# The second half's minimum of 174 of 512 score rows started from a constant and joined by GpSimd

### What is the reference?

```python
def attn(x, w_in, b_in, w_out, b_out):      # x (16, 2048, 1024), 16 heads of 64
    x_proj = (x @ w_in.T + b_in).reshape(b, l, h, -1)
    q, k, v = jnp.split(x_proj, 3, axis=-1)
    att = jnp.einsum('blhd,bmhd->blmh', q, k) * scale
    att = jax.nn.softmax(att, axis=2)
    opt = jnp.einsum('blmh,blhd->blhd', att, v).reshape(b, l, d)
    return opt @ w_out.T + b_out

x = x + attn(layernorm(x), ...)
h = layernorm(x); h_prev = h shifted by one token
xr = mu_r * h + (1 - mu_r) * h_prev;  xk = mu_k * h + (1 - mu_k) * h_prev
x = x + sigmoid(xr @ W_r.T) * (square(relu(xk @ W_k.T)) @ W_v.T)
```

### What was edited?

In pairs for which `min_by_pool` holds, the second half's pass on VectorE starts its minimum from a constant instead of the first half's minimum, and no longer waits for it. GpSimd takes the smaller of the two half minima into a new column tile `nx`, and ScalarE's exponential waits for that and reads it as its bias. Such pairs are, in windows 1 to 6, those numbered 0 to 8, 20, 21, 30 and 31 of the window, in window 7 those numbered 0 to 8, and none in window 0: 87 pairs, 174 rows.

```diff
--- before.py
+++ after.py
@@ -112,6 +112,19 @@
     return at, between
 
 
+def min_by_pool(p):
+
+    w, q = p // 32, p % 32
+    if w == 0 or (w == 7 and q >= 9):
+        return False
+    return q < 9 or q in (20, 21, 30, 31)
+
+
+def min_no(r):
+
+    return sum(1 for k in range(r + 1) if min_by_pool(k // 2))
+
+
 def last_block(put, mid):
 
     for half in range(2):
@@ -252,6 +265,8 @@
             order.append(("score", p, mh))
             if p == 0 and mh == 0:
                 add(("grp", "K", 0, 0, 3))
+            if mh == 1 and min_by_pool(p):
+                order.append(("min", 2 * p))
             while pend:
                 order.append(("ev",) + pend.pop(0))
             for item in between[i]:
@@ -259,6 +274,8 @@
             order.append(("rowb", p, mh))
             if mh == 0 and p > 0:
                 order.append(("exp", 2 * p - 1))
+            if mh == 1 and min_by_pool(p):
+                order.append(("min", 2 * p + 1))
             if mh == 1:
                 order.append(("exp", 2 * p))
             if p > 0 and not any(item[0] == "grp" for item in at[i]):
@@ -438,6 +455,7 @@
     rz = sb("rz", 64, F32)
     alpha = sb("alpha", 128, F32)
     nm = sb("nm", 8, F32)
+    nx = sb("nx", 4, F32)
     st = sb("st", 4 * 12, F32)
     mv = sb("mv", 4 * 2, F32)
     rs_t = sb("rs_t", 4 * 4, F32)
@@ -484,6 +502,7 @@
     s_sc = sem("scores_done")
     s_row = sem("row_half_out")
     s_exp = sem("exp_done")
+    s_min = sem("row_min_made")
     s_bn = sem("stats_step")
     s_mv = sem("moments_made")
     s_rstd = sem("rstd_step")
@@ -803,6 +822,9 @@
                         elif r >= 64:
                             e.wait_ge(s_norm, 32)
                         e.tensor_scalar(s_rows(r, 0), src, 1.0, BIG, op0=OP.mult, op1=OP.min,
+                                        accum_out=col).then_inc(s_row, 1)
+                    elif min_by_pool(p):
+                        e.tensor_scalar(s_rows(r, 1), src, 1.0, BIG, op0=OP.mult, op1=OP.min,
                                         accum_out=col).then_inc(s_row, 1)
                     else:
                         e.wait_ge(s_row, 4 * p + ab + 1)
@@ -950,10 +972,15 @@
                 r = item[1]
                 p, ab = r // 2, r % 2
                 w, d, lt = pair_of(p)
-                e.wait_ge(s_row, 4 * p + 3 + ab)
+                if min_by_pool(p):
+                    e.wait_ge(s_min, min_no(r))
+                    low = nx[:, r % 4:r % 4 + 1]
+                else:
+                    e.wait_ge(s_row, 4 * p + 3 + ab)
+                    low = nm[:, (r % 4) * 2 + 1:(r % 4) * 2 + 2]
                 zc = (w % 2) * 64 + lt * 16 + 2 * d + ab
                 e.activation(s_full(r), s_full(r), AF.Exp,
-                             bias=nm[:, (r % 4) * 2 + 1:(r % 4) * 2 + 2], scale=-1.0,
+                             bias=low, scale=-1.0,
                              accum_out=zb[:, zc:zc + 1]).then_inc(s_exp, 1)
             elif kind == "turn" and not by_dve(item[1]):
                 n = item[1]
@@ -1119,6 +1146,13 @@
                 e.wait_ge(s_rstd, 3 * n + 2)
                 e.tensor_scalar(rs_t[:, 4 * j + 2:4 * j + 3], mv[:, 2 * j:2 * j + 1], rs_t[:, 4 * j + 1:4 * j + 2], -1.0,
                                 op0=OP.mult, op1=OP.mult).then_inc(s_rstd, 1)
+            elif kind == "min":
+                r = item[1]
+                e.wait_ge(s_exp, r - 3)
+                e.wait_ge(s_row, 4 * (r // 2) + 3 + r % 2)
+                o = (r % 4) * 2
+                e.tensor_scalar(nx[:, r % 4:r % 4 + 1], nm[:, o + 1:o + 2], nm[:, o:o + 1], -BIG,
+                                op0=OP.min, op1=OP.max).then_inc(s_min, 1)
             elif kind == "vmul" and item[2] < 3:
                 _, w, lt = item
                 e.wait_ge(s_al, 14 + 2 * lt + 1)
```

### What does the profiler show before the change?

How to read it: one execution, slowest core, us unless ns; L and a number is a source line. 1 busy time by engine, 2 the same in 40 slices (tenths; PEclk the granted TensorE clock), 3 DMA queues, 4 the chain that set the end, 5 groups by cost and what they waited for, 6 DMA issues and landing times.

```text
span 1442.1 us, 26830 instructions; the slowest of 8 cores (1431.4 to 1442.1 us)
## 1 busy us (share of the span) xinstructions
PE 1308.7 (91%) x6734; PEld 471.7 (33%) x6734; DVE 1352.6 (94%) x2311; ACT 1336.2 (93%) x1548; POOL 807.7 (56%) x887
## 2 busy tenths in 40 slices
PE   6887889899998999989998999989998999998988
PEld 4322223233332333323332333323332333333344
DVE  6899999899999999999999999999999999998985
ACT  5799999899999999999999999999999999998952
POOL 4211112497536963496634966496727963496861
PEclk9999999999999999999999999999999999999999
DMA  8999669645773545624763136532563235335551
GB/s 244 173 200 168 162 90 250 155 113 161 198 168 89 146 134 191 126 77 135 206 157 89 59 132 198 130 98 88 189 159 92 71 130 177 104 106 161 172 202 60
DMA packets 153209, 207.61 MB, mean 144 GB/s; under 512 B 119971, under 2 KB 119971, under 8 KB 139942
## 3 DMA queue, kind: packets, MB, share of 16 engines
q1 hardware_dynamic: 151526, 187.02, 44.8%
q0 software_dynamic: 1536, 18.88, 9.7%
HBM read 173.08 MB, written 37.76 MB: 146 GB/s over the span
## 4 chain that ended last, share of the span: by engine, by line
issue 30%; DVE 28%; PE 22%; ACT 8%; DMA 6%; POOL 4%; DVEq 1%; SPq 1%; ACTq 0%; POOLq 0%
PE pacc L785 16%; DVE srow L805 11%; DVE srow L809 11%; ACT srow L955 6%; PE sg L696 4%; DMA x_r<-x_in 2%; DVE st L828 2%; DMA srow<-x_in 2%; DMA wbuf<-wscr 1%; DVE x_ln L809 1%; DVE x_ln L805 1%; PE pacc L776 1%; ACT x_ln L955 1%; DMA optT<-opb 1%; ACT qb L1000 0%
## 5 line engine op out<-in xcount | busy, mean ns | idle before, releaser
L955 ACT ACTIVATE srow<-srow,nm 128x2048 f32<-128x2048 f32 x404 | 817.2, 2024 | 29.8 <-DVE srow L809 28.5
L809 DVE TENSOR_SCALAR_CACHE_REDUCE srow<-sg,nm 128x1024 f32<-128x1024 f32 x404 | 506.6, 1280 | 11.8 <-PE sg L696 8.9
L805 DVE TENSOR_SCALAR_CACHE_REDUCE srow<-sg 128x1024 f32<-128x1024 f32 x404 | 482.6, 1216 | 10.0 <-PE sg L696 4.8
L696 PE MATMUL sg<-kb,qb 64*128 64x512 bf16 x2048 | 311.0, 380 | 80.0 <-DVE srow L809 32.0
L955 ACT ACTIVATE x_ln<-x_ln,nm 128x2048 f32<-128x2048 f32 x108 | 219.5, 2033 | 10.3 <-DVE x_ln L809 9.1
L785 PE MATMUL pacc<-wbuf,optT 128*128 128x512 bf16 x928 | 220.1, 380 | 3.6 <-DVE x_r L934 1.5
L785 PE MATMUL pacc<-hT,wbuf 128*128 128x512 bf16 x768 | 186.5, 387 | 4.7 <-ACT kb L993 0.6
L696 PEld LDWEIGHTS sg<-kb,qb 64*128 64x128 bf16 x2048 | 63.2, 94 | 304.8 <-issue 304.7
L785 PE MATMUL pacc<-xkT,wbuf 128*128 128x512 bf16 (+1 forms) x672 | 144.9, 361 | 5.2 <-ACT tmp L1030 1.5
L809 DVE TENSOR_SCALAR_CACHE_REDUCE x_ln<-sg,nm 128x1024 f32<-128x1024 f32 x108 | 138.4, 1282 | 10.7 <-PE sg L696 6.1
L805 DVE TENSOR_SCALAR_CACHE_REDUCE x_ln<-sg 128x1024 f32<-128x1024 f32 x108 | 132.1, 1223 | 11.9 <-PE sg L696 9.4
(11 more groups left out here) (121 smaller groups left out, 1585.3 us busy)
## 6 DMA issues: line engine op xcount, KB each, us to landing
wbuf<-wscr SPq DMA_DIRECT2D x93, 1024.0 KB, 5.4
x_r<-x_in SPq DMA_DIRECT2D x46, 512.0 KB, 8.9
wscr<-wpk POOLq DMA_DIRECT2D x14, 1024.0 KB, 13.3
out_tm<-x_r SPq DMA_DIRECT2D x56, 256.0 KB, 3.1
hscr<-kb SPq DMA_DIRECT2D x24, 256.0 KB, 19.2
x_ln<-x_in SPq DMA_DIRECT2D x8, 512.0 KB, 20.0
srow<-x_in SPq DMA_DIRECT2D x6, 512.0 KB, 19.5
srow<-wscr SPq DMA_DIRECT2D x3, 1024.0 KB, 5.3
```

The costliest lines, as they stand in the source:

```text
L696: mm = e.matmul(sg[(2 * n + ab) % 3][:, h * 512:(h + 1) * 512], qb[r0:r0 + 64, qo:qo + 128], kb[r0:r0 + 64, ko + h * 512:ko + (h + 1) * 51 ...
L805: e.tensor_scalar(s_rows(r, 0), src, 1.0, BIG, op0=OP.mult, op1=OP.min, accum_out=col).then_inc(s_row, 1)
L809: e.tensor_scalar(s_rows(r, 1), src, 1.0, nm[:, (r % 4) * 2:(r % 4) * 2 + 1], op0=OP.mult, op1=OP.min, accum_out=col).then_inc(s_row, 1)
L955: e.activation(s_full(r), s_full(r), AF.Exp, bias=nm[:, (r % 4) * 2 + 1:(r % 4) * 2 + 2], scale=-1.0, accum_out=zb[:, zc:zc + 1]).then_inc ...
```

### How long did it take before?

| | |
|---|---|
| measured time, median of 2 runs | 1445.74 us (1443.34 to 1448.14) |
| the profiled execution's own time | 1443.63 us |
| its span, slowest of 8 cores | 1442.1 us (1431.4 to 1442.1) |
| granted TensorE clock of the cores | 0.992 to 0.996 |
| PE busy | 1308.7 us (91%) |
| DVE (VectorE) busy | 1352.6 us (94%) |
| ACT (ScalarE) busy | 1336.2 us (93%) |
| POOL (GpSimd) busy | 807.7 us (56%) |
| PE weight loads busy | 471.7 us (33%) |

### What was expected?

ScalarE and VectorE were taken to share the limit. VectorE's gain passed on, 5.5 us, less 3 us for hand-overs, gave a net 2.5 us: 1445.7 to 1443 us, range 1435 to 1454 us.

### What happened to the run time?

Change in run time: +1.4%.

The kernel with the change takes 1465.86 us (median of 11 runs, 1463.48 to 1472.29) against 1447.3 us for the kernel before in the same sessions: the ratio is 1.0144, with a 95% interval of 1.0122 to 1.0166. It is slower by 1.4%, 20.8 us, and the forecast was 1443 us with a range up to 1454. Some executions on record are in a second, slower state of the chip, and each ratio here, with the difference in us that follows from it, compares fast executions alone, so it is not quite the ratio of the two medians.

What follows compares the result with a forecast made beforehand.

Steps and rivals of the forecast that it cites:

- its load is no issue: GpSimd, 450 to 610 us: busy only 102.46 of 160 us, so 174 added one-column operations were not expected to matter.
- the count of rows that pay for the hand-over: Exponentials waiting for GpSimd's join: some five of the 87 even rows pay 0.6 us each, 3 us in all.
- The price: Between VectorE's row and ScalarE's exponential: two hand-overs and the one-column GpSimd operation, estimated at 0.6 us.
- on even rows only: The hop was to cost nothing on odd rows, which wait in ACT's queue behind the even row's exponential.
- the first pairs of a window pay nothing: First nine pairs of a window: ScalarE runs back to back behind VectorE, so VectorE's gain is slack and the hop free.
- later in the window: Where ACT does wait for DVE, 1.18 us before one exponential: DVE's gain counts, with the hop charged against it.
- VectorE's gain: 174 second passes, each 0.064 us shorter: 11.1 us less DVE work, about half of it, 5.5 us, reaching the end.
- The way to the other side: Hop delays half the even rows: 44 x 0.6 = 26 us less 5, 1467 us; only slower by over 2% got odds, 0.04.

### Why was the prediction wrong?

The main cause of the 20.8 us is ScalarE's new wait for GpSimd. Before the change no exponential waited for GpSimd. With the join, ScalarE sat idle 37.6 us until GpSimd had made its minima, its waits before exponentials grew from 37.6 to 60.3 us in all, and TensorE and VectorE stopped behind it. With the same GpSimd operations at the same places and nobody waiting for them the kernel was 1.0012 times the one before (0.9995 to 1.0029). With only eight of the 174 rows joined, those that stand behind mixing, squaring and gating work in one window, it was already 11.9 us slower.

The wait costs in two ways, and the prediction missed both.

The first step that failed is the sentence that GpSimd was busy 102.46 of 160 us, "so its load is no issue". A share over 160 us says how much room an engine has, not when its next result comes. GpSimd walks its instructions in order and is several microseconds behind at some places. In the stretch that matters it ran without a gap to speak of from 833 to 845 us: the row's halves were out at 840.88 us and the join was made at 845.13. In the changed kernel's trace 19 of the 42 waits, with 20.5 us, are of this kind, GpSimd being 1.3 to 4.3 us late. With the 48 rows of the later pairs alone joined, where the queue is nearly all of the wait, the kernel was 14.1 us slower. The Trainium skill ("Perfetto Trace Analysis", Identifying the Most-Contended Engine) takes occupancy for a fair measure of how close GPSIMD is to its limit, and under Optimization Strategy goes on to ask of a gap which instruction updates the semaphore that ends it. The traces agree with the second: the 58% of GpSimd after the change names no bottleneck, and the releaser of ACT's gaps does.

The second step that failed is the count of rows that pay for the hand-over, five, which together with 0.6 us each made 3 us. The price was about right: where ScalarE waited and GpSimd was free, the exponential started 0.53 us behind its row, where it was 0.10 us before, so the way over GpSimd cost 0.43 us more. But 23 of the 42 waits in the changed kernel, with 17.1 us, are of this kind, and most of them are in the first nine pairs of a window, which were to pay nothing. Only the 0.43 us of each is new, about 10 us by this estimate; the rest of such a wait was there before, for VectorE. Nor did the cost fall on even rows only: eight odd rows waited as well.

That the first pairs of a window pay nothing rested on a row at 572 us, where ScalarE copies V out and runs behind VectorE. It doesn't hold for all nine. The wait of 1.18 us at 601.57 us, given in the prediction as one "later in the window", is itself of pair 7 of window 3. Before the even rows of pairs 4 to 7 of that window ScalarE waited for VectorE already in the kernel before (0.26 to 1.18 us), and in pair 8 the join stood behind the steps of a norm's scale too. Before the even rows of pairs 6 to 8 ScalarE waited 0.4 to 2.1 us for GpSimd after the change. The loss isn't seen in those slots, since row buffers in hand bridge it; it comes out from slot 18 on, where VectorE waits for a row to be free. In the kernel with the early pairs alone joined that was 1.04 us at slot 24 of window 3, and nothing there in the kernel before. That kernel was 10.2 us slower, and its trace is longer in slots 18 to 39 alone. How much of that is the hand-over and how much the queue no run has separated.

VectorE's gain was over-rated as well. The passes fell from 1280 to 1220 ns and DVE's busy time by 10 us, near the 11.1 us that were worked out. Half of it, 5.5 us, was to reach the end; with VectorE's part alone the kernel was 2.2 us faster, by its interval between 4.9 us faster and 0.4 us slower. The new pace of VectorE isn't what hurt.

The way to the other side was named with 1467 us and given a small chance: 44 even rows, for which ScalarE waits on VectorE's freshest row, at 0.6 us each. Its mechanism was there, but not in that size: some 23 such waits at 0.43 us. More than half of the waiting, 20.5 of 37.6 us, is GpSimd's queue, which it did not have. That 1467 us is so near the 1465.86 measured is luck.

Left open: the kernel with 80 rows joined at mostly quiet places is still 4.0 us slower (1.0017 to 1.0039). Its trace shows 4.2 us of waits for GpSimd, which would fit, but VectorE's starts in windows 1 to 7 are only 0.8 us longer than in the trace before, and no run was spent on it.

### What carries over to other kernels?

Before a result on the critical path is handed to a half-idle engine, look in the timeline at what stands ahead of it in that engine's queue at each of the places, not at its share of busy time. While nobody waits for a late helper its backlog shows in no wait of the profile before. Then look where the consumer is waiting for the producer's freshest result: there the hand-over is paid in full even if the helper is free, here 0.43 us. If such a hand-over is wanted, choose the places one by one: 80 rows at mostly quiet ones cost a third of what 8 rows at bad ones did.

### What did the runs show of the hardware?

Short stops of ScalarE went with a lower clock of TensorE. After 3.73 us of waiting the next group of eight matmuls in window 4 took 3.31 us where such a group takes 1.89, and the granted clock of the stretches from 840 to 860 us was 0.93 and 0.90; it was 1.00 again from 860 to 870 us, and in each 10 us stretch from 820 to 850 us of the kernel before. With only eight rows joined, those of four pairs of window 4, two waits of ScalarE with 6.8 us went with 9.8 us more in that window, and the stretch from 890 to 900 us had a clock of 0.72, so part of it ran at the lower of the two levels, 1.2 GHz. The Trainium skill ("TensorE: Matmul & The Clock Gate", Part 1, What's actually happening) says that the idle array falls to half rate and that busy time releases it; the traces agree, with 3.31 against 1.89 us for the same eight matmuls.

The start from a constant instead of a column took 60 ns off a pass of 1280 ns on VectorE: 1220 ns for the second halves that were changed, as the first halves, which always start from a constant, take 1214.

The way of a one-column result over GpSimd took 0.43 us with GpSimd free: it started 0.17 to 0.19 us after VectorE's pass, ran 0.26 us, and the exponential began about 0.1 us behind it, 0.53 us after the row in place of 0.10.
